# Feed forward of a decoder layer: one VectorE pass writes the 16-bit integers, and copies of turned tiles wait for an earlier tile

### Which function is being tuned?

```python
def activation_quant(x):
    scale = 127.0 / jnp.clip(jnp.max(jnp.abs(x), axis=-1, keepdims=True), EPS, None)
    return jnp.clip(jnp.round(x * scale), -128, 127) / scale

def bitlinear(x, w, b):
    xn = rmsnorm(x)
    xq = xn + stop_gradient(activation_quant(xn) - xn)
    wq = w + stop_gradient(weight_quant(w) - w)      # -1, 0 or 1, over a scale
    return jnp.einsum('bsi,oi->bso', xq, wq) + b

h = bitlinear(x, w1, b1)                 # 2048 x 1024
h = jax.nn.gelu(h, approximate=False)
return bitlinear(h, w2, b2)              # 2048 x 256, added to x
```

### What was edited?

VectorE's second pass subtracts the rounding constant, clamps on one side only and writes `q2` in 16 bits, once the turn of the tile two before is done. ScalarE's `to_bf16` and the semaphore `rounded` are gone. ScalarE's copy of tile t waits for `y_ready` of tile t-2 instead of tile t-1, and its loop is written out.

```diff
-            def to_bf16(t, i):
-                act.wait_ge(rounded, t + 1)
-                act.activation(q2[i][:, :], h[:, bass.ds(t, 1), :].rearrange("p o d -> p (o d)"), ACT.Copy, bias=-ROUND
-                               ).then_inc(q2_ready, 1)
-
             def copy_turned(t, i):
                 act.wait_ge(turned2, t + 1)
                 act.activation(q2T[i]..., turn[i][:, :], ACT.Copy).then_inc(q2T_ready, 1)
...
             gelus(NT // GT - 1, range(GT - 1))
-            to_bf16(0, 0)
             gelus(NT // GT - 1, range(GT - 1, GT))
-            to_bf16(1, 1)
             copy_turned(0, 0)
             square_sums(NT // GT - 1)
             roots(LATE)
-            with act.Fori(0, NT // 2 - 1) as r:
-                for i in range(2):
-                    t = 2 * r + i
-
-                    act.wait_ge(turned2, t + 1)
-                    to_bf16(t + 2, i)
-
-                    act.wait_ge(y_ready, t + 1)
-                    copy_turned(t + 1, 1 - i)
-            copy_turned(NT - 1, 1)
+            for t in range(1, NT):
+                if t > 1:
+                    act.wait_ge(y_ready, t - 1)
+                copy_turned(t, t % 2)
...
-            def quantize(t):
+            def quantize(t, i):
                 hv = h[:, bass.ds(t, 1), :].rearrange("p o d -> p (o d)")
                 dve.tensor_scalar(hv, hv, factor[:, bass.ds(t, 1)], ROUND, ALU.mult, ALU.add).then_inc(factored, 1)
                 dve.wait_ge(factored, t + 1)
-                dve.tensor_scalar(hv, hv, ROUND + LEVELS, ROUND - LEVELS - 1, ALU.min, ALU.max
-                                  ).then_inc(rounded, 1)
+                if not isinstance(t, int) or t >= 2:
+
+                    dve.wait_ge(turned2, t - 1)
+                dve.tensor_scalar(q2[i][:, :], hv, ROUND, -LEVELS - 1, ALU.subtract, ALU.max).then_inc(q2_ready, 1)
```

More of the change, by code:

```diff
@@ L2019, in feed_forward @@
         gelu_done, h_seen = m.sem("gelu_done"), m.sem("h_seen")
-        factored, rounded, q2_ready = m.sem("factored"), m.sem("rounded"), m.sem("q2_ready")
+        factored, q2_ready = m.sem("factored"), m.sem("q2_ready")
         turned2, q2T_ready = m.sem("turned2"), m.sem("q2T_ready")
@@ L2226, in _ @@
             for t in range(Q_AHEAD // 2):
-                quantize(t)
+                quantize(t, t % 2)
             for t in range(LATE.start, NT):
@@ L2235, in _ @@
                 for i in range(2):
-                    quantize(2 * r + i + Q_AHEAD)
+                    quantize(2 * r + i + Q_AHEAD, i)
                     finish(2 * r + i, i)
```

### What did one profiled run look like?

How to read it: one execution, slowest core, us unless ns; L and a number is a source line. 1 busy time by engine, 2 the same in 40 slices (tenths; PEclk the granted TensorE clock), 3 DMA queues, 4 the chain that set the end, 5 groups by cost and what they waited for, 6 DMA issues and landing times. The chain is left out here.

```text
span 1387.7 us, 21414 instructions
## 1 busy us (share of the span) xinstructions
PE 1258.5 (91%) x8155; PEld 702.7 (51%) x8156; DVE 829.1 (60%) x1709; ACT 703.1 (51%) x956; POOL 118.0 (9%) x127
## 2 busy tenths in 40 slices
PE   6988999999999999999699989799999977999546
PEld 2433444444444444443346655577777655888314
DVE  4965999999999999990465552111111146223696
ACT  3225777777777777779410011122222215455597
POOL 3300000000000000000000063000000053000300
PEclk8895999999999999999799999999999987999869
DMA  6590000000000000000720021444444253000001
GB/s 200 97 209 1 13 13 14 13 13 13 13 13 14 13 13 13 2 2 2 283 92 1 0 79 43 158 143 164 161 157 147 89 81 52 1 0 1 19 0 60
DMA packets 55886, 83.35 MB, mean 60 GB/s; under 512 B 8829, under 2 KB 35453, under 8 KB 55294
## 3 DMA queue, kind: packets, MB, share of 16 engines
q1 hardware_dynamic: 51660, 73.05, 17.2%
q0 software_dynamic: 3072, 8.39, 3.2%
q10 hardware_dynamic: 1074, 0.79, 0.2%
HBM read 57.23 MB, written 24.25 MB: 59 GB/s over the span
## 5 line engine op out<-in xcount | busy, mean ns | idle before, releaser
L735 DVE TENSOR_REDUCE max_part<-ring 128x1 f32<-128x512 f32 x768 | 479.5, 685 | 52.3 <-PE ring L491 50.4
L700 ACT ACTIVATE probs<-scores 128x1024 f32<-128x1024 f32 (+1 forms) x416 | 421.3, 1026 | 107.7 <-PE scores L523 96.8
L523 PE MATMUL scores<-q_aug,k_aug 52*128 52x512 f32 (+1 forms) x832 | 294.1, 462 | 11.3 <-DMA q_aug<-max_rows 9.1
L491 PE MATMUL ring<-k_aug,q_aug 50*128 50x512 f32 x768 | 288.0, 462 | 5.5 <-DVE max_part L735 3.5
L537 PE MATMUL acc<-probs,values 128*32 128x256 f32 (+1 forms) x3328 | 269.7, 397 | 2.3 <-ACT acc_sb L688 0.4
L491 PEld LDWEIGHTS ring<-k_aug,q_aug 50*128 50x128 f32 x768 | 121.8, 190 | 173.2 <-DVE max_part L735 131.2
L1538 DVE TENSOR_TENSOR ehidden<-esilu,egu 128x320 f32<-128x320 f32 x64 | 31.2, 488 | 205.5 <-ACT esilu L1501 205.5
L1442 PE MATMUL egu<-slot_rowsT,ew 128*128 128x320 f32 x512 | 142.9, 438 | 3.5 <-DMA ew<-in_ew 3.5
L537 PEld LDWEIGHTS acc<-probs,values 128*32 128x32 f32 (+1 forms) x3328 | 66.8, 108 | 135.0 <-issue 85.7
L523 PEld LDWEIGHTS scores<-q_aug,k_aug 52*128 52x128 f32 (+1 forms) x832 | 117.5, 185 | 30.0 <-ACT probs L700 14.5
L1064 PE MATMUL gu<-tokT,sw_sb 128*128 128x512 f32 x256 | 117.5, 603 | 4.4 <-DVE hidden L1156 4.3
(11 more groups left out here) (252 smaller groups left out, 1245.3 us busy)
## 6 DMA issues: line engine op xcount, KB each, us to landing
ew<-in_ew SPq DMA_DIRECT2D x48, 512.0 KB, 4.7
q_aug<-q_parts SPq DMA_DIRECT2D x90, 64.0 KB, 2.3
slots_in<-zeros SPq DMA_DIRECT2D x4, 1280.0 KB, 15.0
q_parts<-parts SPq DMA_DIRECT2D x8, 512.0 KB, 6.8
slot_rows<-slots_in SPq DMA_DIRECT2D x32, 128.0 KB, 4.1
slots_out<-y_sb SPq DMA_DIRECT2D x32, 128.0 KB, 1.8
k_aug<-k_parts SPq DMA_DIRECT2D x18, 200.1 KB, 8.4
k_parts<-parts SPq DMA_DIRECT2D x6, 512.0 KB, 5.7
```

The source lines that it names most:

```text
L491: last = pe.matmul(b[:, :], q_aug[at:at + ROWS_MASKED, slot, pair, qt * P:(qt + 1) * P], k_aug[at:at + ROWS_MASKED, HG // 2 * g + pair, k ...
L523: last = pe.matmul(scores[pair][0:rows, par, :], k_aug[at:at + ROWS_ALL, HG // 2 * g + pair, t * P:t * P + rows], q_aug[at:at + ROWS_ALL, ...
L700: act.activation(probs[slot][0:rows, 2 * pair:2 * pair + 2, :], scores[pair][0:rows, :, :], ACT.Exp, scale=SCORE_SCALE).then_inc(score_fre ...
L735: dve.tensor_reduce(part[:, qt, 2 * pair + par, k:k + 1], b[:, :], AX.X, ALU.max).then_inc(ring_free, 1)
```

### How fast was the old version?

| | us |
|---|---|
| median of 3 runs (lowest to highest) | 1383.3 (1381.11 to 1402.38) |
| profiled execution, its own time | 1390.2 |
| span of its profile | 1387.7 |
| TensorE busy, whole span | 1258.5 |
| VectorE busy, whole span | 829.1 |
| ScalarE busy, whole span | 703.1 |
| from 1364 to 1370 us: TensorE, VectorE, ScalarE busy of 6.00 | 4.23, 5.32, 5.42 (granted clock 1.00) |
| from 1340 to 1346 us: the same | 2.65, 5.93, 5.74 (granted clock 0.50) |
| 8 transposes of a tile (L2090) at clock 0.50, at 1.00 | 1.03, 0.62 |
| 8 matmuls of a tile (L2097) at clock 0.50, at 1.00 | 1.89, 1.05 |
| VectorE's finish of a tile (L2222); start of tile 11's, of tile 15's | 0.48; 1376.60, 1383.88 |
| ScalarE's conversion of one tile (L2141), 16 times | 1.04 to 1.06 |

### What happened to the run time?

Run time stayed within half a per cent, down by 0.45%.

| | before | after |
|---|---|---|
| median of 8 runs (lowest to highest), us | 1382.16 (1379.24 to 1402.38) | 1377.6 (1372.43 to 1379.33) |
| ratio of the times, 95% interval | | 0.9955 (0.9935 to 0.9974) |
| span of the profiled execution, us | 1387.7 | 1370.3 |
| granted clock over the span | 0.946 | 0.954 |
| start of the first quantizing pass, us | 1339.86 | 1328.18 |

The kernel became 0.45% faster (0.26% to 0.65%), 6.2 us by the ratio; the medians of all runs lie 4.6 us apart. The spans of the two profiles differ by 17.4 us, but only the last row belongs to the change; call it "the part". It is measured from the first pass over tile 0 (L2214 before, L2201 after) to the end of the finish of tile 15.

The account below looks back on a forecast made before the run. The prediction took a ring of copy and matmuls to bound the loop, then VectorE. Terms of -1.0 ahead, -3.0 in and -3.0 behind the loop, less 0.7 for waits, took 1383.3 to 1377.0 us, range 1371 to 1383.5.

Parts of the forecast that it names:

- No engine is full; the ring of matmuls and copy sets the period.: Loop over tiles: next copy waits for this tile's matmuls and next matmuls for that copy, giving 2.16 us a tile.
- The change cuts the ring, then VectorE binds at 1.79 us a tile.: Loop over tiles: copies run beside the previous tile's matmuls, so VectorE's two quantizing passes and finish set 1.79 us.
- The 1.5 us forecast for TensorE: Loop over tiles: TensorE was claimed to need about 1.5 us a tile at full clock.
- Writing 16 bits costs VectorE nothing.: VectorE's second pass: 16-bit output from f32 input should cost nothing, on 1252 ns against 1224 for f32.
- Ahead of the loop, -1.0 us.: Before the loop: ScalarE loses two conversions before the last root, removing VectorE's 1.01 us idle; claimed -1.0 us.
- In the loop, -3.0 us, less 0.7 for waits at TensorE's lower clock.: VectorE's twelve loop rounds: 3.0 us saved, less about 0.7 waiting for turns of the tile two before.
- the forecast without its allowance: VectorE's loop rounds: the 3.0 us saving, before taking off about 0.7 us for waits at TensorE's lower clock.
- the whole sum: Savings ahead of, in and behind the loop: together -7.0 us, before the 0.7 us for VectorE's waits.
- Behind the loop, -3.0 us.: Last four tiles: at TensorE's 1.5 us and less instead of 2.16, the end follows in 4.3 us, not 7.3.
- The strongest way to the other side, TensorE staying at 1.2 GHz through the loop,: Loop: TensorE's order binds, 16 tiles at 2.8 us instead of 2.16, ending near 1391 us; slower by over 2%: 0.01.

### Why the prediction came true where it did, and where it didn't

The main cause of the measured gain (ratio 0.9955, 0.9935 to 0.9974, some 6 us of 1382) is that the copy of a turned tile no longer waits for the product of the tile just before it. Before, copy and matmuls alternated, 1.03 + 1.06 us and gaps, 2.16 us a tile; after, they overlap and VectorE sets 1.78 to 1.88 us. "The part" is the last part of the kernel, from the first quantizing pass to the end of the last finish, 44.50 us before. With that wait put back and everything else of the change kept, the period was 2.17 us again, and the part took 42.76 us, 1.74 less. With the wait alone moved, and ScalarE converting as before, it took 39.89 us, 4.61 less. With both it took 38.82 and 38.08 us in two profiles, 5.68 and 6.42 less. By kernel times alone the two halves can't be ranked (ratios 0.9962, 0.9928 to 0.9997, and 0.9948, 0.9911 to 0.9985); the traces rank them.

**"No engine is full; the ring of matmuls and copy sets the period."** True: with the old wait in the changed kernel the same links came back, and from tile 3's matmuls to the end it took 26.28 us, as before the change.

**"The change cuts the ring, then VectorE binds at 1.79 us a tile."** True in kind, at 1.78 and 1.87 us in turn. With one VectorE pass left out in twelve tiles, the part fell from 38.08 us, in the profile whose clock rose at about the same place, to 34.07. The 1.5 us forecast for TensorE was too high and harmless: its matmuls and transposes of one tile take 1.32 us where nothing holds them. The 1.48 us a tile measured without that pass is near 1.5 by luck, since it belongs to a ring through TensorE and VectorE together.

**"Writing 16 bits costs VectorE nothing."** True: 694 ns, and 694 ns for the f32 output before. The Trainium skill, "VectorE: DVE Perf Modes", section "What auto-detection actually checks", has the faster mode for one source depend on source and destination both lying in SBUF, while only the 16-bit modes want every tensor in 16 bits; by that rule, a 16-bit output beside an f32 input keeps f32's rate, and the trace agrees.

**"Ahead of the loop, -1.0 us."** Measured -1.10: with ScalarE's two early conversions gone, its last root was ready before VectorE asked. With only the wait moved, the idle of 1.01 us was still there.

**"In the loop, -3.0 us, less 0.7 for waits at TensorE's lower clock."** This is the step that was mis-sized. From the late scales to the end of tile 11 VectorE gained 1.67 us in one profile and 2.42 in the other (26.05 against 24.38 and 23.63), where -2.3 was forecast. The waits for transposes were real in the first profile, 0.46 and 0.45 us, and cost 0.74 in all, as allowed for; but they came only because TensorE's clock stayed at 0.50 until about 18 us into the part. In the second it rose at about 15 us and there was no wait. What the forecast left out was a register instruction that the new wait brought to VectorE's own queue, between its two passes. This is the chain of work through VectorE in the kernel after, around the two passes of one tile and of the next (start us, us, what; DVEq is VectorE's sequencer, and "issue" is time in which nothing shown was waited for):

```profile
1347.93 0.75 DVE h L2201
1348.68 0.03 issue
1348.71 0.04 DVEq L2205
1348.75 0.05 issue
1348.80 0.06 DVE q L2206
...
1349.80 0.76 DVE h L2201
1350.56 0.02 issue
1350.58 0.05 DVE q L2206
```

Line 2205 is the new wait, `dve.wait_ge(turned2, t - 1)`. For the first tile of each round of the loop it has an instruction that works out a register; for the second tile it has only a plain wait, which was over at 1349.70, before that tile's first pass began at 1349.80. The register instructions of that wait in the kernel after, and of the wait between the passes (line 2215) in the kernel before (how many, then ns least/median/most, first and last start in us):

```profile
L2205 DVEq ALU_OP  x6: 40/40/40, 1340.7 to 1359.7; - x6
```

```profile
L2215 DVEq ALU_OP  x12: 40/40/40, 1352.7 to 1374.6; - x12
```

The register instruction takes 0.04 us and starts 0.03 us after the first pass has ended, so it stands behind the wait for that pass, and the second pass begins 0.87 us after the first instead of 0.78. The kernel before has a register instruction for each of its twelve tiles in the loop, and its step was 0.78 us all the same; they ran beside or ahead of the first pass, the first one at 1352.7, while the pass of 1352.65 was at work. The step of the next tile:

```profile
1354.44 0.74 DVE L2214 TENSOR_SCALAR h<-h,hidden_factor  x1
1355.22 0.69 DVE L2216 TENSOR_SCALAR h<-h  x1
```

So it isn't the register instruction as such that costs, but its place behind a wait that ends late. Six times 0.09 is 0.5 us. That is the whole difference to the kernel with only the copies' wait moved, whose VectorE has no such instruction and is never held: 23.11 us for the same stretch, where the forecast without its allowance comes to 26.05 - 3.0 = 23.05, against 23.63 here. It is also most of the shortfall of the whole sum in that profile, -6.42 measured for -7.0. A version with four buffers for the 16-bit integers has nine such instructions and nine long steps. The instruction wasn't taken away by itself: working out the value ahead of the wait for the first pass should do that, and no run here tries it.

**"Behind the loop, -3.0 us."** Measured -2.91, 7.28 against 4.37 us for the last four tiles, in both profiles of the change. The reading that these four ran at 2.16 us each is off for the last, whose finish came 0.92 us behind the one ahead (1382.96 to 1383.88); the sum used the measured 7.3 and isn't touched by it. Afterwards the last finishes come 1.32 to 1.35 us apart.

**The strongest way to the other side, TensorE staying at 1.2 GHz through the loop,** didn't happen in any profile. The clock did start low in each, 0.50, and delayed VectorE in one. The price set on it was loose: 16 tiles at 0.64 us more make 10.2 us and an end near 1393.5, not 1391, and 2.8 us a tile is itself too long, as at the lower clock two tiles' matmuls began 2.51 us apart with no gap (1341.97 to 1344.48). The Trainium skill, "TensorE: Matmul & The Clock Gate", "Part 1: The HAM clock gate", says that the array is throttled until its own activity releases it, and that the number of slow matmuls differs from run to run of one kernel. The traces agree with both: the clock was 0.50 at the part's first transposes, which in the changed kernel's first profile came behind 5.46 us without a matmul, and it rose to 1.00 for good with TensorE at work, 18.0 us into the part there and 15.0 in the second profile.

So 1377 against 1377.6 us is closer than the steps deserve: in the profile with the late rise the part fell by 5.68 and not 6.3 us, in the other by 6.42. And the sum started from 1383.3, the median of three runs, where eight gave 1382.16. The 17.4 us between the two profiled spans say nothing of the change: 11.68 of them lie ahead of the part, in code that is the same.

### What carries over to other kernels?

Where two engines alternate over a pair of buffers, look whether each wait names the tile that last used that buffer, or the one after it: a wait one tile too late turns two links that could overlap into a ring, and taking work off an engine that idles in the ring gains nothing while the ring runs (here the conversion alone brought 1.74 us, all of it ahead of tile 3's matmuls, and the wait alone 4.61). Before forecasting, add up the next engine at its free-running period, and read the stretches before and behind the loop too: here they gave 4.0 of the 5.7 us. Where two passes of one engine depend on each other, look what stands between them in its queue: here 0.04 us of register work cost 0.09 us a time. Judge a gain of half a per cent by the length of the part that changed, in more than one profile.

### What did the runs show of the hardware?

- TensorE's clock rose at different times over the same work. Two profiles of one kernel have tile 2's matmuls at 13.79 us into the part; in one the engine reached the upper level within them, at about 15 us, in the other only about 3 us later. (In the first of these the clock had been at 1.00 once before, from 4.8 to 8.2 us into the part.) In the kernel before the two profiles have about 15.0 and 17.9. It moved the part by 0.74 us in the changed kernel and by 0.84 in the one before.
- A register instruction of 0.04 us that works out a wait's value cost 0.09 us where it stood behind the wait for the first of two dependent VectorE passes: 0.78 us from start to start became 0.87, in six tiles of twelve. Where it ran beside or ahead of the first pass, as in the kernel before, the step stayed at 0.78.
- ScalarE's 1024-wide passes overlap: each is recorded with 1.03 to 1.07 us, but back to back they begin 0.91 to 0.95 us apart (the kernel with only the copies' wait moved).
